# A state-space block and a gated feed-forward on one NeuronCore: diagonal products done two chunks at a time

## The chip, the cores and the metric

The kernel runs on one core of one Trainium2 chip. Its metric is the device time of one execution in microseconds. The core has TensorE (matrix products into eight PSUM banks), VectorE, ScalarE and GpSimd for element-wise work, and SyncE, which here issues nearly all DMAs. The engines run side by side and meet at semaphores.

## The reference, cut to what matters

The input is 1024 tokens of 512 features. A layer norm, a Mamba2 block with 128 heads of 64 channels, a residual add, then a SwiGLU feed-forward with its own norms. The change touches only the scan of the Mamba2 block, which works on 8 chunks of 128 tokens:

```python
Gm = jnp.einsum('bclhn,bcshn->bclsh', Cc, Bc)
M = Gm * Lmat.transpose(0, 2, 3, 4, 1)
Y_diag = jnp.einsum('bclsh,bcshp->bclhp', M, X)
B_decay = Bc * decay_states.transpose(0, 2, 3, 1)[..., None]
states = jnp.einsum('bclhn,bclhp->bchpn', B_decay, X)
...
new_states = jnp.einsum('bzjh,bzhpn->bjhpn', decay_chunk, states)
prev_states = new_states[:, :-1]
Y_off = jnp.einsum('bclhn,bchpn->bclhp', Cc, prev_states) * sdo[..., None]
y = (Y_diag + Y_off).reshape(b, L, H, P) + D_res
```

Per chunk there is a diagonal part (what the chunk's own tokens give each other, through a decay matrix and a masked product of C and B), an off-diagonal part (C times the state carried in) and the state handed on. The result is gated with silu of a projection, normed and projected back.

## The kernel before, in words

The 128 heads are done in 8 groups `J` of 16 heads, and each group in two halves `q` of 8 heads; a half is a call of `unit`. A half first projects its four tiles of 128 channels (`hs_tile`), convolves and transposes them, and starts on its gate projection, which is cut into eight halves of 512 tokens (`gate_half`, 12 matmuls of 128x512 each, through `project`, lines 60 to 62). Gate halves 0 to 2 come before the chunk loop; the dict `FOLLOW` says after which chunk each of the other five stands.

The chunk loop of a half (lines 1501 to 1532 on TensorE) does for each chunk `c`, in this order:

- `YO`: the off-diagonal product, C times the state (line 1508, bank 0), from chunk 1 on;
- `ST`: the chunk's contribution to the state (line 1516, bank 1), to chunk 6;
- the sums: `sum_decays` for chunk `c + 1` (line 1453, `D`, banks 2 and 3), two bf16 matmuls;
- `YD`: the diagonal product (line 1528, bank 7), eight matmuls with 64 columns of weights, the two heads of a pair to the two halves of the output partitions;
- perhaps a gate half.

The other engines follow it. ScalarE takes the absolute value of the sums (line 1078) and their exponential into `m_t[c % 2]` (line 1083). VectorE multiplies that by the masked C B product (`decay_products`, line 1227), which `YD` then reads; it forms `y_off` from `YO` (line 1277), the new state from `ST` and what GpSimd has decayed (line 1282, `carried`, line 1418), and adds `YD` (line 1287, semaphore `s_y1`) and `y_off` (line 1294, `s_y2`) to the output `hsc`. SyncE loads B, C and the masked product of a chunk in one DMA into `bcg[c % 2]` (`load_bcg`, line 975; 768 KB), two chunks ahead. Each engine runs its instructions in the order of the code; nothing is reordered by a scheduler.

After the two halves of a group come 16 steps of the output projection (lines 1538 to 1550), each 12 matmuls; step 0 writes banks 4 to 7 in turn.

Of the kernel before, what the change touches and what calls it, by code (L numbers as in the profile page):

```python
# [22 lines left out]
ALU = mybir.AluOpType  # L23
ACT = mybir.ActivationFunctionType

P = 128
# [22 lines left out]
def wait(eng, sem, value):  # L49

    if isinstance(value, int) and value <= 0:
        return
    eng.wait_ge(sem, value)
# [819 lines left out]
def heads(nc, a):  # L873
# [8 lines left out]
    with ctx:  # L882
# [3 lines left out]
        def sem(name):  # L886
            return ctx.enter_context(nc.semaphore("h_" + name))
# [18 lines left out]
        s_raw, s_cpar = a["hs_raw"], a["hs_cpar"]  # L906
        s_hi, s_lo, s_mm = a["hs_hi"], a["hs_lo"], a["hs_mm"]
        s_sums, s_nwt, s_dts = sem("sums"), sem("nwt"), sem("dts")
        s_bcg = [sem(f"bcg{s}") for s in range(2)]
        s_tap, s_taps = a["hs_tap"], a["hs_taps"]  # L910
        s_cv = s_taps[-1]
        s_silu, s_skip, s_tr, s_tev = sem("silu"), sem("skip"), sem("tr"), sem("tev")
# [12 lines left out]
        U = [banks(4, 2), banks(6, 2)]  # L925
        TR = banks(0, 2)
        GATE = [banks(4), banks(5)]
        D, YD, YO, ST = banks(2, 2), banks(7), banks(0), banks(1)
        EARLY = (0, 1, 2)
        FOLLOW = {0: 3, 1: 4, 3: 5, 5: 6, 6: 7}  # L930
        SPLIT = {0: 0, 4: 1, 7: 2}

        AHEAD = 6
# [32 lines left out]
        with nc.Block() as block:  # L966
            @block.sync
            def _(sp):
# [5 lines left out]

                def load_bcg(J, q, c):

                    wait(sp, s_yd, done8(J, q, max(c - 1, 0)))
                    sp.dma_start(bcg[c % 2][:, :, :, :], bcg_dram[c, :, UP * q:UP * q + UP, :, :])\
                      .then_inc(s_bcg[c % 2], 16)

                def load_ecs(J, q, c):

# [238 lines left out]
            def _(dve):  # L1221
                def decay_products(J, q, c):

                    dve.wait_ge(s_dexp, done8(J, q, c) + 1)
                    dve.wait_ge(s_bcg[c % 2], 16 * (8 * J + 4 * q + c // 2 + 1))
                    v = m_t[c % 2][:, :, :].rearrange("p r (i l) -> p r i l", i=UP)
                    dve.tensor_tensor(v, v, bcg[c % 2][:, :, 2, :].unsqueeze(1).to_broadcast([P, 2, UP, P]),  # L1227
                                      ALU.mult).then_inc(s_m, 1)
# [21 lines left out]
                def unit(J, q, started):  # L1250
                    first = UT * q
                    for i in range(UP):
                        m = tile4(J, q, i)
                        dve.wait_ge(s_tap, m + 1)
                        for s in range(1, TAPS):
                            if started and not i:
                                break
                            dve.scalar_tensor_tensor(hb[i % 2][:, s:], U[i % 2][:, :L - s],  # L1258
                                                     cpar[:, 4 * q + i, TAPS - 1 - s:TAPS - s],
                                                     hb[i % 2][:, s:], ALU.mult, ALU.add)\  # L1260
                               .then_inc(s_taps[s - 1], 1)
                            if s < TAPS - 1:
                                dve.wait_ge(s_taps[s - 1], m + 1)
                        split_lo(dve, J, first + i + 2)
                        if q:
                            gate_y(J, 0, i)
                    decay_products(J, q, 0)
                    split_lo(dve, J, first + UP + 2)
                    dve.wait_ge(s_skip, tile4(J, q, UP))
                    for c in range(NC):  # L1270
                        y = hsc[:, 4 * q:4 * q + UP, tok(c)]
                        if c:
                            dve.wait_ge(s_yo, done7(J, q, c))
                            loads = 4 * (2 * J + q) + c // 2 + 1 if c % 2 else 3 * (2 * J + q) + c // 2
                            dve.wait_ge(s_ecs[c % 2], 32 * loads)
                            wait(dve, s_y2, done7(J, q, c - 1))
                            dve.tensor_tensor(y_off[:, :], YO, edec[c % 2][:, :], ALU.mult).then_inc(s_t1, 1)
                        if c < NC - 1:
                            dve.wait_ge(s_s, done7(J, q, c + 1))
                            if c:  # L1280
                                dve.wait_ge(s_carry, done6(J, q, c))
                                ins = dve.tensor_tensor(state[(c + 1) % 2][:, :], carried[:, :], ST, ALU.add)
                            else:
                                ins = dve.tensor_copy(state[1][:, :], ST)
                            ins.then_inc(s_state, 1)
                        dve.wait_ge(s_yd, done8(J, q, c) + 1)
                        dve.tensor_tensor(y, y, YD.rearrange("p (i l) -> p i l", i=UP), ALU.add)\
                           .then_inc(s_y1, 1)
                        if c + 1 < NC:
                            decay_products(J, q, c + 1)  # L1290
                        if c:
                            dve.wait_ge(s_y1, done8(J, q, c) + 1)
                            dve.wait_ge(s_t1, done7(J, q, c))
                            dve.tensor_tensor(y, y, y_off[:, :].rearrange("p (i l) -> p i l", i=UP), ALU.add)\
                               .then_inc(s_y2, 1)
                        if c in SPLIT:
                            split_lo(dve, J, first + UP + 3 + SPLIT[c])
                        if q and c in (5, 6):
                            product_lo(J, c - 5)
# [135 lines left out]
            def _(pe):  # L1435
# [47 lines left out]
                def unit(J, q, started):  # L1483
# [14 lines left out]
                    gate_half(J, q, 1)  # L1498
                    transposes(J, q, 3)
                    gate_half(J, q, 2)  # L1500
                    for c in range(NC):
                        b, s = bcg[c % 2], c % 2
                        pe.wait_ge(s_bcg[s], 16 * (8 * J + 4 * q + c // 2 + 1))
                        if c:
                            pe.wait_ge(s_state, done7(J, q, c))
                            wait(pe, s_t1, done7(J, q, c - 1))
# [12 lines left out]
                        if c + 1 < NC:  # L1519
                            pe.wait_ge(s_dexp, done8(J, q, c) + 1)  # L1520
                            sum_decays(J, q, c + 1)
                        pe.wait_ge(s_m, done8(J, q, c) + 1)
                        if c:
                            pe.wait_ge(s_y1, done8(J, q, c))
                        for i in range(UP):
                            for r in range(2):
                                x0 = i * P + r * HD
                                last = pe.matmul(YD[r * HD:(r + 1) * HD, tok(i)], hst[:, c, x0:x0 + HD],  # L1528
                                                 m_t[s][:, r, tok(i)], start=True, stop=True)
                        last.then_inc(s_yd, 1)  # L1530
                        if c in FOLLOW:
                            gate_half(J, q, FOLLOW[c])

                def norm_group(J, started):
# [3 lines left out]
                    for k in range(2 * G):  # L1538
# [4 lines left out]
                        pe.wait_ge(s_glo, 16 * J + k + 1)  # L1543
                        pe.wait_ge(s_lo, JW * J + 2 * UT + k + 1)
                        for t in range(4):
                            if k == 0 and t == 3:
                                pe.wait_ge(s_y1, done8(J, 1, NC))
                            last = out_rows(pe, banks(4 - 4 * half + t), g_hi[k % 2], g_lo[k % 2],
                                            w_hi[k % 2], w_lo[k % 2], tok(t), i == 0, i == G - 1)
                        last.then_inc(s_mm, 1)  # L1550
# [316 lines left out]
```

## Time and profile before

| | before |
|---|---|
| median of 3 runs | 1974.6 us (1974.3 to 1975.12) |
| the profiled execution, own time | 1975.63 us |
| its span in the trace | 1973.8 us |
| mean granted TensorE clock | 0.992 of full |
| TensorE matmul busy | 1890.7 us (96%) |
| VectorE busy | 1386.8 us (70%) |
| ScalarE busy | 1100.9 us (56%) |
| GpSimd busy | 514.8 us (26%) |
| the 128 loads of `bcg` | 768.0 KB each, 5.0 us to landing in the median |

The span runs from the first to the last profiled instruction; 1.8 us of the execution lie outside it. Matmuls are pipelined: the time that one costs is the distance from its start to the next one's start, not its duration. An fp32 matmul of the program stands as two in the trace, so `YO` and `ST` are x8 there and `YD` is x16.

### The profile page before, as it was taken

To read this page: it belongs to the slowest core of one execution; us is meant where nothing else is said; L and a number is where in the kernel's file an instruction comes from. 1 tells how busy PE (TensorE), PEld (TensorE's weight loads), DVE (VectorE), ACT (ScalarE), POOL (GpSimd) and SP (SyncE) were. 2 spreads that over 40 slices of the span, in tenths; PEclk is the share of its full clock that TensorE was granted. 3 is DMA by queue.
4 is the path that set the end of the run, shared out by engine and by line. 5 is a ranking of instruction groups with operands and counts; after the bars stand their busy time and mean duration, and the time that the engine had idled before them with its cause. 6 is when DMAs were issued, how large, how long until landed. Compare 5 with 4: busy or idle time off the path is not lost. (4 is left out here: it accounts for less than half of the span.)

```text
span 1973.8 us, 29951 instructions
## 1 busy us (share of the span) xinstructions
PE 1890.7 (96%) x10834; PEld 1532.5 (78%) x10834; DVE 1386.8 (70%) x1644; ACT 1100.9 (56%) x1368; POOL 514.8 (26%) x369
## 2 busy tenths in 40 slices
PE   6798999999999999999999999999999999989997
PEld 5687877887788778877887788778877887767886
DVE  7765778577857785779577857786779677973236
ACT  4543676467645764576467646764676467653133
POOL 1340342034203420342044204320432043300001
PEclk9998999999999999999999999999999999989999
DMA  2365534342434343434343434343434443521122
GB/s 93 97 184 160 164 102 148 118 145 100 150 119 145 99 145 123 144 100 145 121 147 100 144 119 149 100 145 119 144 101 144 123 139 100 191 81 38 48 70 80
DMA packets 121791, 240.96 MB, mean 122 GB/s; under 512 B 18560, under 2 KB 45824, under 8 KB 121664
## 3 DMA queue, kind: packets, MB, share of 16 engines
q1 hardware_dynamic: 119280, 235.27, 37.9%
q0 software_dynamic: 2384, 3.94, 0.6%
q8 instruction: 87, 1.43, 0.3%
q14 instruction: 40, 0.33, 0.0%
HBM read 221.33 MB, written 17.83 MB: 121 GB/s over the span
## 5 line engine op out<-in xcount | busy, mean ns | idle before, releaser
L60 PE MATMUL psum<-xT_hi,w_hi 128*128 128x512 f32 x1256 | 515.1, 410 | 26.5 <-DVE w_lo L1055 10.4
L62 PE MATMUL psum<-xT_hi,w_lo 128*128 128x512 f32 x1256 | 495.1, 394 | 0.0
L61 PE MATMUL psum<-xT_lo,w_hi 128*128 128x512 f32 x1256 | 494.4, 394 | 0.0
L1407 POOL TENSOR_TENSOR hsc<-hb,cpar 128x1024 f32<-128x1024 f32 x64 | 137.4, 2146 | 887.2 <-ACT hb L1144 887.2
L1258 DVE SCALAR_TENSOR_TENSOR hb<-psum,cpar,hb 128x1023 f32<-128x1023 f32 x189 | 242.2, 1282 | 129.1 <-ACT hb L1125 124.6
L60 PEld LDWEIGHTS psum<-xT_hi,w_hi 128*128 128x128 f32 x1256 | 238.5, 190 | 98.1 <-issue 21.8
L62 PEld LDWEIGHTS psum<-xT_hi,w_lo 128*128 128x128 f32 x1256 | 238.3, 190 | 52.8
L61 PEld LDWEIGHTS psum<-xT_lo,w_hi 128*128 128x128 f32 x1256 | 239.0, 190 | 44.8
L1227 DVE TENSOR_TENSOR m_t<-m_t,bcg 128x1024 f32<-128x1024 f32 x128 | 186.3, 1455 | 92.1 <-ACT m_t L1083 91.3
L68 PE MATMUL psum<-w_hi,g_hi 128*128 128x512 f32 x512 | 205.2, 401 | 3.7 <-DVE g_lo L1311 2.9
L1078 ACT ACTIVATE psum<-psum 128x1024 f32<-128x1024 f32 x128 | 129.5, 1012 | 131.5 <-PE psum L1453 131.5
L70 PE MATMUL psum<-w_hi,g_lo 128*128 128x512 f32 x512 | 202.0, 395 | 0.0
L69 PE MATMUL psum<-w_lo,g_hi 128*128 128x512 f32 x512 | 201.9, 394 | 0.0
L1392 POOL TENSOR_TENSOR xdec<-rows_sb,dts 128x512 f32<-128x512 f32 x112 | 146.3, 1315 | 129.3 <-PE psum L1516 123.9
L1048 ACT ACTIVATE w_hi<-w_raw,nwt 128x512 fp32r<-128x512 f32 x128 | 92.4, 722 | 124.3 <-PE psum L70 123.7
L1059 DVE SCALAR_TENSOR_TENSOR w_lo<-w_raw,nwt,w_hi 128x512 fp32r<-128x512 f32 x128 | 95.8, 748 | 89.5 <-ACT w_hi L1048 89.4
L1096 ACT ACTIVATE gate<-psum 128x512 f32<-128x512 f32 x128 | 76.6, 598 | 135.7 <-PE psum L62 135.7
L1528 PEld LDWEIGHTS psum<-m_t,rows_sb 128*64 128x64 f32 x2048 | 109.2, 136 | 54.1 <-issue 30.5
L1083 ACT ACTIVATE m_t<-psum,ln_bound 128x1024 f32<-128x1024 f32 x128 | 142.8, 1115 | 10.6 <-ACT psum L1078 0.4
L1055 DVE TENSOR_TENSOR w_lo<-w_raw,w_hi 128x512 fp32r<-128x512 f32 x126 | 124.2, 986 | 32.8 <-ACT w_hi L1045 32.8
L1528 PE MATMUL psum<-m_t,rows_sb 128*64 128x128 f32 x2048 | 140.1, 279 | 3.0
L1125 ACT ACTIVATE hb<-psum,cpar 128x1024 f32<-128x1024 f32 x63 | 75.8, 1203 | 98.6 <-PE psum L62 85.5
(169 smaller groups left out, 3071.6 us busy)
## 6 DMA issues: line engine op xcount, KB each, us to landing
bcg<-bcg_scratch SPq DMA_DIRECT2D x128, 768.0 KB, 5.0
w_raw<-w_main SPq DMA_DIRECT2D x256, 256.0 KB, 2.7
edec<-ecs_scratch SPq DMA_DIRECT2D x224, 128.0 KB, 4.4
w_raw<-w_ffn SPq DMA_DIRECT2D x22, 256.0 KB, 2.6
w_raw<-w_down SPq DMA_DIRECT2D x22, 256.0 KB, 2.5
w_raw<-w_bcdt SPq DMA_DIRECT2D x17, 256.0 KB, 2.9
bcg_scratch<-hb SPq DMA_DIRECT2D x8, 512.0 KB, 3.4
bcg_scratch<-pb_st SPq DMA_DIRECT2D x8, 512.0 KB, 3.6
```

What stands on the lines that cost most here:

```text
L60: pe.matmul(out, w_hi[:, w], x_hi[:, kc, cols], start=(kc == 0), stop=False)
L61: pe.matmul(out, w_hi[:, w], x_lo[:, kc, cols], start=False, stop=False)
L62: last = pe.matmul(out, w_lo[:, w], x_hi[:, kc, cols], start=False, stop=(kc == KC - 1))
L68: pe.matmul(out, x_hi[:, rows], w_hi[:, :], start=first, stop=False)
L69: pe.matmul(out, x_hi[:, rows], w_lo[:, :], start=False, stop=False)
L70: return pe.matmul(out, x_lo[:, rows], w_hi[:, :], start=False, stop=final)
L1083: act.activation(m_t[c % 2][:, :, :], D.rearrange("p (r n) -> p r n", r=2), ACT.Exp, bias=a["ln_bound"][:, :], scale=-1.0).then_inc(s_dexp, 1)
L1227: dve.tensor_tensor(v, v, bcg[c % 2][:, :, 2, :].unsqueeze(1).to_broadcast([P, 2, UP, P]), ALU.mult).then_inc(s_m, 1)
L1258: dve.scalar_tensor_tensor(hb[i % 2][:, s:], U[i % 2][:, :L - s], cpar[:, 4 * q + i, TAPS - 1 - s:TAPS - s], hb[i % 2][:, s:], ALU.mult, A ...
L1392: pool.tensor_tensor(pairs(xdec[c % 2][:, :]), pairs(hst[:, c, :]), by_head(0, c, q), ALU.mult).then_inc(s_xdec, 1)
L1407: pool.tensor_tensor(hsc[:, 4 * q + i, :], hb[i % 2][:, :], cpar[:, 4 * q + i, TAPS + 1:TAPS + 2].to_broadcast([P, L]), ALU.mult).then_inc ...
L1528: last = pe.matmul(YD[r * HD:(r + 1) * HD, tok(i)], hst[:, c, x0:x0 + HD], m_t[s][:, r, tok(i)], start=True, stop=True)
```

## The change

Five things, all in `heads`:

- TensorE does `YD` no longer in every chunk. In each odd chunk it does that of the even chunk before and its own, one behind the other, into banks 6 and 7 (`diagonal`).
- `FOLLOW` is moved: gate halves 3, 4, 5, 6, 7 now stand after chunks 0, 1, 2, 4, 6 instead of 0, 1, 3, 5, 6.
- On VectorE the two adds of `YD` stand together in the odd chunk, after that chunk's `y_off` add.
- The load of a chunk is two DMAs: B and C (512 KB), which waits for the `ST` of two chunks before, and the masked product (256 KB), which waits for that chunk's `decay_products`. Each has its own semaphore (`s_bc`, `s_gd`). In DRAM the pieces that lie together are 1024 and 512 bytes instead of 6144.
- Step 0 of the output projection waits for the adds of both banks, at its third and its fourth tile.

```diff
-        D, YD, YO, ST = banks(2, 2), banks(7), banks(0), banks(1)
+        D, YD, YO, ST = banks(2, 2), [banks(6), banks(7)], banks(0), banks(1)
...
-        FOLLOW = {0: 3, 1: 4, 3: 5, 5: 6, 6: 7}
+        FOLLOW = {0: 3, 1: 4, 2: 5, 4: 6, 6: 7}
...
-                    wait(sp, s_yd, done8(J, q, max(c - 1, 0)))
-                    sp.dma_start(bcg[c % 2][:, :, :, :], bcg_dram[c, :, UP * q:UP * q + UP, :, :])\
-                      .then_inc(s_bcg[c % 2], 16)
+                    if c < 2:
+                        wait(sp, s_yd, done8(J, q, 0))
+                    else:
+                        sp.wait_ge(s_s, done7(J, q, c - 1))
+                    sp.dma_start(bcg[c % 2][:, :, 0:2, :], bcg_dram[c, :, UP * q:UP * q + UP, 0:2, :])\
+                      .then_inc(s_bc[c % 2], 16)
+                    if c >= 2:
+                        sp.wait_ge(s_m, done8(J, q, c - 1))
+                    sp.dma_start(bcg[c % 2][:, :, 2, :], bcg_dram[c, :, UP * q:UP * q + UP, 2, :])\
+                      .then_inc(s_gd[c % 2], 16)
...
+                    def diagonal(c):
+
+                        y = hsc[:, 4 * q:4 * q + UP, tok(c)]
+                        dve.wait_ge(s_yd, done8(J, q, c) + 1)
+                        wait(dve, s_y2, done7(J, q, c))
+                        dve.tensor_tensor(y, y, YD[c % 2].rearrange("p (i l) -> p i l", i=UP), ALU.add)\
+                           .then_inc(s_y1, 1)
...
-                        dve.wait_ge(s_yd, done8(J, q, c) + 1)
-                        dve.tensor_tensor(y, y, YD.rearrange("p (i l) -> p i l", i=UP), ALU.add)\
-                           .then_inc(s_y1, 1)
-                        if c + 1 < NC:
-                            decay_products(J, q, c + 1)
                         if c:
-                            dve.wait_ge(s_y1, done8(J, q, c) + 1)
                             dve.wait_ge(s_t1, done7(J, q, c))
...
+                        if c % 2:
+                            diagonal(c - 1)
+                            diagonal(c)
+                        if c + 1 < NC:
+                            decay_products(J, q, c + 1)
...
+                    def diagonal(c):
+
+                        pe.wait_ge(s_m, done8(J, q, c) + 1)
+                        if c >= 2:
+                            pe.wait_ge(s_y1, done8(J, q, c - 1))
+                        for i in range(UP):
+                            for r in range(2):
+                                x0 = i * P + r * HD
+                                last = pe.matmul(YD[c % 2][r * HD:(r + 1) * HD, tok(i)], hst[:, c, x0:x0 + HD],
+                                                 m_t[c % 2][:, r, tok(i)], start=True, stop=True)
+                        last.then_inc(s_yd, 1)
...
-                        pe.wait_ge(s_m, done8(J, q, c) + 1)
...
+                        if c % 2:
+                            diagonal(c - 1)
+                            diagonal(c)
                         if c in FOLLOW:
                             gate_half(J, q, FOLLOW[c])
...
-                            if k == 0 and t == 3:
-                                pe.wait_ge(s_y1, done8(J, 1, NC))
+                            if k == 0 and t >= 2:
+                                pe.wait_ge(s_y1, done8(J, 1, NC - 3 + t))
```

TensorE's row in chunks 2 and 3 of a half, before (`bcg,state` is `YO`, `xdec,bcg` is `ST`, `sums_mv,sums_st` the sums, `m_t,rows_sb` is `YD`; each gate half is 12 rows of lines 60 to 62, of which the first stands):

```order
L1508 MATMUL psum<-bcg0,state0 128x128 x4
L1516 MATMUL psum<-xdec0,bcg0 128x128 x4
L1453 MATMUL psum<-sums_mv,sums_st 128x512 x2
L1528 MATMUL psum<-m_t0,rows_sb 64x128 x8
L1508 MATMUL psum<-bcg1,state1 128x128 x4
L1516 MATMUL psum<-xdec1,bcg1 128x128 x4
L1453 MATMUL psum<-sums_mv,sums_st 128x512 x2
L1528 MATMUL psum<-m_t1,rows_sb 64x128 x8
L60 MATMUL psum<-xT_hi,w_hi0 128x512
...
L1508 MATMUL psum<-bcg0,state0 128x128 x4
```

The same place now:

```order
L1535 MATMUL psum<-bcg0,state0 128x128 x4
L1543 MATMUL psum<-xdec0,bcg0 128x128 x4
L1468 MATMUL psum<-sums_mv,sums_st 128x512 x2
L60 MATMUL psum<-xT_hi,w_hi0 128x512
...
L1535 MATMUL psum<-bcg1,state1 128x128 x4
L1543 MATMUL psum<-xdec1,bcg1 128x128 x4
L1468 MATMUL psum<-sums_mv,sums_st 128x512 x2
L1524 MATMUL psum<-m_t0,rows_sb 64x128 x8
L1524 MATMUL psum<-m_t1,rows_sb 64x128 x8
L1535 MATMUL psum<-bcg0,state0 128x128 x4
```

The gate half has moved from behind chunk 3 to between chunks 2 and 3, and chunk 2's `YD` from before it to behind chunk 3's sums, directly ahead of chunk 3's own.

VectorE's row over chunks 1 and 2, before (`y_off` from `YO`; `state` the new state; `hsc<-hsc,psum` the add of `YD`; `m_t` the product with the mask; `hsc<-hsc,y_off` the second add):

```order
L1277 TENSOR_TENSOR y_off<-psum,edec1 128x512
L1282 TENSOR_TENSOR state0<-carried,psum 128x512
L1287 TENSOR_TENSOR hsc<-hsc,psum 128x4x128
L1227 TENSOR_TENSOR m_t0<-m_t0,bcg0 128x1024
L1294 TENSOR_TENSOR hsc<-hsc,y_off 128x4x128
L1277 TENSOR_TENSOR y_off<-psum,edec0 128x512
L1282 TENSOR_TENSOR state1<-carried,psum 128x512
```

And now:

```order
L1293 TENSOR_TENSOR y_off<-psum,edec1 128x512
L1298 TENSOR_TENSOR state0<-carried,psum 128x512
L1304 TENSOR_TENSOR hsc<-hsc,y_off 128x4x128
L1283 TENSOR_TENSOR hsc<-hsc,psum 128x4x128 x2
L1235 TENSOR_TENSOR m_t0<-m_t0,bcg0 128x1024
L1293 TENSOR_TENSOR y_off<-psum,edec0 128x512
L1298 TENSOR_TENSOR state1<-carried,psum 128x512
```

The add of `YD` has left the even chunks; in the odd ones two stand together behind the `y_off` add, and the product with the mask for the next chunk comes after them.

## Rows read from the trace of the kernel before

**Rows 1.** The page: its head and part 1, busy time by engine.

```profile
span 1973.8 us, 29951 instructions
PE 1890.7 (96%) x10834; PEld 1532.5 (78%) x10834; DVE 1386.8 (70%) x1644; ACT 1100.9 (56%) x1368; POOL 514.8 (26%) x369
```

**Rows 2.** TensorE's waits: waiter, releaser, us in total, times, longest.

```profile
PE psum L1508 <- DVE state L1282: 5.5, 8, 0.7
...
PE psum L68 <- DVE g_lo L1311: 2.9, 8, 0.4
```

**Rows 3.** Busy time by stretch: sums over eight `q=0` loops, then `q=1`; one `q=1`.

```profile
sum 315.68, PE 313.66 PEld 255.90 DVE 250.51 ACT 163.72 POOL 112.91; mean PE 39.21 PEld 31.99 DVE 31.31 ACT 20.47 POOL 14.11
...
483.93:523.92 39.99, 39.19 (x315) 32.00 (x315) 33.73 (x40) 23.52 (x30) 20.44 (x14) 1.00 0.54 172
...
sum 319.96, PE 313.41 PEld 255.97 DVE 271.82 ACT 188.35 POOL 163.68; mean PE 39.18 PEld 32.00 DVE 33.98 ACT 23.54 POOL 20.46
```

**Rows 4.** TensorE's timeline, chunks 2 and 3: start us, duration, instruction, count.

```profile
421.92 0.59 PE L1453 MATMUL psum<-sums_mv,sums_st 128*128 128x512 bf16 x2
422.44 1.09 PE L1528 MATMUL psum<-m_t,rows_sb 128*64 128x128 f32 x16
423.47 1.16 PE L1508 MATMUL psum<-bcg,state 128*128 128x128 f32 x8
424.46 1.06 PE L1516 MATMUL psum<-xdec,bcg 128*128 128x128 f32 x8
425.36 0.59 PE L1453 MATMUL psum<-sums_mv,sums_st 128*128 128x512 bf16 x2
426.08 1.09 PE L1528 MATMUL psum<-m_t,rows_sb 128*64 128x128 f32 x16
427.10 0.50 PE L60 MATMUL psum<-xT_hi,w_hi 128*128 128x512 f32 x1
...
429.97 1.06 PE L1508 MATMUL psum<-bcg,state 128*128 128x128 f32 x8
```

**Rows 5.** TensorE's timeline ahead of the next loop: sums, then 12 projection matmuls.

```profile
466.11 0.59 PE L1453 MATMUL psum<-sums_mv,sums_st 128*128 128x512 bf16 x2
466.36 0.58 PE L60 MATMUL psum<-xT_hi,w_hi 128*128 128x512 f32 x1
...
469.31 0.39 PE L60 MATMUL psum<-xT_hi,w_hi 128*128 128x512 f32 x1
```

**Rows 6.** Timelines of ScalarE and VectorE at chunk 3; waits ahead of line 1528.

```profile
423.65 1.11 ACT L1083 ACTIVATE m_t<-psum,ln_bound 128x1024 f32<-128x1024 f32 x1
...
424.80 1.22 DVE L1227 TENSOR_TENSOR m_t<-m_t,bcg 128x1024 f32<-128x1024 f32 x1 [0.52 <-ACT m_t L1083]
...
  DVE m_t L1227: 21.7, 40
```

**Rows 7.** Timelines in the `q=1` loop, chunks 1 to 3: GpSimd, VectorE, TensorE.

```profile
492.86 1.51 POOL L1418 TENSOR_TENSOR carried<-state,dts 128x512 f32<-128x512 f32 x1
...
494.48 0.69 DVE L1282 TENSOR_TENSOR state<-carried,psum 128x512 f32<-128x512 f32 x1 [0.43 <-POOL carried L1418]
...
497.85 1.09 PE L1528 MATMUL psum<-m_t,rows_sb 128*64 128x128 f32 x16
499.61 1.13 PE L1508 MATMUL psum<-bcg,state 128*128 128x128 f32 x8 [0.67 <-DVE state L1282]
```

**Rows 8.** DMA issues, KB each and median landing; all `bcg` landings, shortest to longest.

```profile
bcg<-bcg_scratch SPq DMA_DIRECT2D x128, 768.0 KB, 5.0
...
bcg_scratch<-hb SPq DMA_DIRECT2D x8, 512.0 KB, 3.4
...
DMA to landing us min/median/max: 4.2/5.0/9.2
```

**Rows 9.** Timelines in the output projection, its third step: VectorE, TensorE.

```profile
529.38 0.68 DVE L1311 TENSOR_TENSOR g_lo<-hsc,g_hi 128x512 fp32r<-128x512 f32 x1
...
530.12 0.50 PE L68 MATMUL psum<-w_hi,g_hi 128*128 128x512 f32 x1 [0.38 <-DVE g_lo L1311]
```

More of the change, by code:

```diff
@@ L908, in heads @@
         s_sums, s_nwt, s_dts = sem("sums"), sem("nwt"), sem("dts")
-        s_bcg = [sem(f"bcg{s}") for s in range(2)]
+        s_bc = [sem(f"bc{s}") for s in range(2)]
+        s_gd = [sem(f"gd{s}") for s in range(2)]
         s_tap, s_taps = a["hs_tap"], a["hs_taps"]
@@ L1224, in decay_products @@
                     dve.wait_ge(s_dexp, done8(J, q, c) + 1)
-                    dve.wait_ge(s_bcg[c % 2], 16 * (8 * J + 4 * q + c // 2 + 1))
+                    dve.wait_ge(s_gd[c % 2], 16 * (8 * J + 4 * q + c // 2 + 1))
                     v = m_t[c % 2][:, :, :].rearrange("p r (i l) -> p r i l", i=UP)
@@ L1500, in unit @@
                     gate_half(J, q, 2)
+                    def diagonal(c):
[8 more added lines that the diff above has]
+                        last.then_inc(s_yd, 1)
                     for c in range(NC):
                         b, s = bcg[c % 2], c % 2
-                        pe.wait_ge(s_bcg[s], 16 * (8 * J + 4 * q + c // 2 + 1))
+                        pe.wait_ge(s_bc[s], 16 * (8 * J + 4 * q + c // 2 + 1))
                         if c:
@@ L1521, in unit @@
                             sum_decays(J, q, c + 1)
-                        pe.wait_ge(s_m, done8(J, q, c) + 1)
[L1523 to L1530, printed above, removed]
+                        if c % 2:
+                            diagonal(c - 1)
+                            diagonal(c)
                         if c in FOLLOW:
```

## The prediction

> **What bounds the kernel now.** I read the page's busy times first: TensorE is at 96% of the span, VectorE at 70%, nothing else near [rows 1]. The reader is to see that only what TensorE issues, or the gaps between its groups, can move the time. Its waits come second: two of them lie where the change works, the off-diagonal product waiting for the state (5.5 us in 8 waits, one per group of heads) and the output projection waiting for the low part of its input (2.9 us in 8) [rows 2]. Third, the busy times by stretch, with each chunk loop cut from its first `ST` to the end of its last `YD`: the eight loops of the first halves sum to 315.7 us, those of the second halves to 320.0, at full granted clock [rows 3]. So 636 of 1974 us are open to the change. Last, TensorE's timeline inside a loop, read by distances from start to start, since its busy share hides small gaps [rows 4].
>
> **Joins between kinds of matmul.** The same matmuls run before and after; what moves is which group follows which. In the loop [rows 4]: sums to `YD` 0.52 (421.92 to 422.44), `YD` itself 1.03, `YO` behind `YD` 0.99 but `ST` behind `YO` 0.90 for the same four matmuls, and `YD` to the end of a gate half behind it 1.02 + 2.87 (427.10 to 429.97). So `YO` pays about 0.09 for standing behind `YD`. Before, five gate halves stand behind a `YD`, and seven `YD` behind sums. Now four gate halves stand directly behind sums and four `YD` behind another `YD`, in place of four joins of sums to `YD` and four of `YD` to gate half; all other joins stay in number. Sums and gate half directly together are seen ahead of the next loop: 466.11 to 469.31 for the two sums matmuls and twelve of projection, 3.20 us [rows 5]. Before, the two pieces took 0.52 + 2.87 = 3.39. The gain is 0.19 a time, four times in each of 16 loops: 12.2 us.
>
> This holds the second `YD` to its bare 1.02. No row shows two behind one another; inside one group its matmuls alternate between the two halves of the output at an even pace (1.02 for 16), and a new group continues that alternation. Bounds: 0 and the 0.09 that another change of kind costs, times 64, 5.8 us. I take 0. The Trainium skill, TensorEngine Tiling, Key Properties, says that a change of tiling mode drains the engine while a change of tile does not; by that too the second group is free, which no run here shows yet.
>
> For the gain of 0.19 itself the bounds are 0 (a gate half as slow behind sums as behind `YD`) and 0.19.
>
> **The waits for the mask product.** In chunks 3 and 5, where no gate half stands ahead, sums to `YD` takes 0.72 (425.36 to 426.08) instead of 0.52 [rows 4]. The reason is on VectorE: the masked product runs from 424.80 for 1.22, to 426.02, right behind the exponential of 423.65 to 424.76 [rows 6]. From the sums' start (421.92) the chain takes 4.1 us and TensorE was there in 3.96. This stands twice in each first half and once in each second half, 24 times: 24 x 0.20 = 4.8 us. (The 40 waits in rows 6 are weight loads too, of which not all delay a matmul.) Now the tightest `YD` comes 3.20 + 0.90 + 0.90 + 0.52 + 1.02 = 6.5 us after its sums, with 2.4 to spare; all 4.8 goes.
>
> **The wait for the state.** In the second halves `YD` of chunk 2 starts at 497.85, and `YO` of chunk 3 at 499.61, 0.67 of it idle [rows 7]. There no gate half stands between, so `ST` to `YO` had 0.52 + 1.02 of cover. Now a gate half stands there, and where none does (chunks 3 to 4, 5 to 6) two `YD` give 0.52 + 2.05. Before, the state let `YO` start 499.61 - 497.85 + 0.52 = 2.3 us behind the `ST`, in the worst case; the smallest cover is now 2.57. I count 5.5 us, the whole of the row [rows 2]. What is late next: the state of chunk 2. GpSimd ends `carried` at 494.37 and VectorE the state at 495.17 [rows 7]. That part hangs on squares and not on TensorE, so it won't move. TensorE now arrives at 483.93 + 0.90 + 3.20 + 0.90 + 0.90 + 0.52 + 2.05 + 2.87 = 495.3. A margin of 0.1; if it fails, some 0.2 in each of 8 groups, 1.6 us.
>
> **The output projection.** Its third step waits 0.38 for VectorE's low part, which ends at 530.06 [rows 9]. Behind the last gate half TensorE now has one more `YD` (1.02) and VectorE one more add of 128x512, 0.68 as in the same row. So the wait shrinks by up to 0.34, 2.7 us in eight groups, and the row holds 2.9 at most [rows 2]. ScalarE's splits wait for TensorE's steps and come 1.0 later too, which can bring as long a wait in a later step: bounds of 2.9 gained and 2.4 lost (0.3 x 8). I take 1.5 us of gain. The new wait for bank 6 costs nothing: VectorE has four operations of 0.68 up to that add, 2.7 us, from about one microsecond behind the last gate half, and the third tile starts 4.4 behind it (0.90 + 2.05 + six projection matmuls, half of 2.87). If that cover went, it would cost the difference once per group.
>
> **Loads.** Each of the 128 loads of 768 KB becomes two, queued on SyncE between the loads of weights and decays. It has room: B and C are now asked for at the end of `ST` two chunks before, over 7.5 us ahead of their use, while a whole load lands in 5.0, the longest in 9.2 [rows 8]. Smaller pieces: the stores of 512 KB in 512-byte pieces land in 3.4 [rows 8]; I take as long as before, bounds 4.2 and 9.2. The mask is wanted by VectorE at least 0.52 + 2.05 + 0.99 + 0.90 + 0.52 + 2.4 = 7.4 us after it is asked for; TensorE stalls from about 9.5. So nothing. VectorE's count of instructions is unchanged, and the second loops keep it busy 34.0 of what becomes some 38.3 us [rows 3]; its slack is the thinnest cover here.
>
> The Trainium skill, DMA: Bandwidth & Descriptors, Rules for kernel authors, says to merge small transfers into one large one. That speaks against the split; by it both loads land later, and it is the slower rival below. The stores' 3.4 us against 5.0 for the larger load do not bear out a steep price.
>
> **Sum.** 12.2 + 4.8 + 5.5 + 1.5 = 24.0 us off the profiled execution of 1975.6 us (span 1973.8 [rows 1] and 1.8 around it): 1951.6. The median of the runs is 1.0 lower, so 1950.6. Check: a loop of a first half goes from 39.46 (315.68 / 8) to 39.46 - 0.76 - 0.40 = 38.3, of a second half from 40.0 to 38.3 too.
>
> **Rivals.**
> - *The joins give less.* What costs is the change from sums to anything, or from fp32 to the projection's type, and the second `YD` pays for its new bank. Then the 12.2 goes and up to 5.8 is paid: only 12 - 6 = 6 us of gain, 1969; half of it gives 1960. Against: 3.20 is measured, though ahead of other neighbours. Chance 0.13 for 1955 to 1970.
> - *VectorE takes over in the second halves.* It is busy 34.0 of 38.3 us, in order, with two adds now behind two `YD`, so the state and the mask products come late. About 0.7 us back per second half and the output projection's 0.3: 8 x 1.0 = 8 us, 1959. For: the margin of 0.1 at chunk 2. Against: from chunk 3 on every state has over half a microsecond. Chance 0.10.
> - *The mask loads land too late: slower.* The place is `decay_products`, the price what a landing takes beyond 9.5 us, in each of six chunks of 16 loops, 96 times. To lose the gain and 4 us more takes 28 / 96 = 0.3 us each, so a typical landing of 9.8; at 10 us, 1950.6 + 96 x 0.5 = 1999. For: 512-byte pieces, and the loop's DMA share already at 0.54 [rows 3]. Against: rows 8. Chance 0.06.
> - *The change doesn't do what it says*, because two `YD` just wait for each other's mask: 1974. Against: 2.4 us to spare. Chance 0.03.
>
> **How the numbers follow.** The forecast, 1946 to 1955 about 1950.6, has 0.66; a gain beyond it 0.02. The range that leaves out two in ten or less: 1945 to 1964, with most of the first two rivals inside. What this kernel's measurement can tell from no change is about 0.2%, 4 us; faster by more than that are the forecast and the first two rivals, 0.90 after 0.01 for a rest of them that ends close to no change; within it 0.04, slower 0.06.
>
> **What would show it.** Right: start-to-start distances of 3.2 for sums plus gate half and 2.05 for two `YD`; no 0.72 in the loop, no wait of `YO` for the state; loops of 38.3 us in both halves. Wrong: a `YD` whose second half starts later than 1.02 behind the first, a wait of `YO` for the state in chunk 2 of second halves, a wait of the masked product for a DMA, or longer waits of the output projection for VectorE.

## The result, and the profile after

The changed kernel takes 1943.8 us in the median of 4 runs (1942.3 to 1944.9) beside 1974.5 us for the kernel before: a ratio of 0.9844, with a 95% interval of 0.9833 to 0.9856, or 30.6 us less. The forecast was 1950.6, and its range ended at 1945.0, so the gain is 6.8 us larger than the forecast and 1.2 us beyond the range. The profiled execution took 1943.68 us, 31.95 less than the one before.

The page's head and busy times of the kernel after answer to [rows 1]:

```profile
span 1941.9 us, 30092 instructions
PE 1865.7 (96%) x10834; PEld 1537.0 (79%) x10834; DVE 1365.8 (70%) x1644; ACT 1099.7 (57%) x1368; POOL 543.8 (28%) x369
```

TensorE has as many matmuls as before and remains the bound at 96%. Its waits, answering to [rows 2], from the list of TensorE's waits (total us, times, longest):

```profile
PE psum L60 <- DVE w_lo L1063: 12.6, 17, 2.7
...
PE psum L68 <- DVE g_lo L1326: 2.4, 8, 0.3
```

The row of `YO` waiting for the state, 5.5 us before, is gone from the list. The wait of the output projection is 2.4 instead of 2.9. The first row was 10.4 before; it moves between 10.4 and 12.7 from kernel to kernel in what follows.

Busy time by stretch, each window a chunk loop from its first `ST` to the end of its last `YD`, first the eight loops of the first halves, then one of a second half (window and length, then PE, PEld, DVE, ACT, POOL, clock, DMA share, GB/s) and the eight of the second halves; [rows 3] had 315.68, 39.99 and 319.96:

```profile
sum 301.36, PE 301.36 PEld 259.19 DVE 242.70 ACT 163.54 POOL 126.55; mean PE 37.67 PEld 32.40 DVE 30.34 ACT 20.44 POOL 15.82
...
479.35:517.24 37.89, 37.89 (x315) 32.33 (x314) 32.73 (x40) 24.28 (x30) 22.40 (x14) 1.00 0.60 181
...
sum 303.10, PE 303.10 PEld 258.59 DVE 263.70 ACT 194.33 POOL 179.20; mean PE 37.89 PEld 32.32 DVE 32.96 ACT 24.29 POOL 22.40
```

The loops lose 14.3 and 16.9 us, 31.2 of the 31.9 us by which the span shrank. So nearly the whole gain lies in the loops, at the same clock (1.00 before and after); a loop takes 37.7 and 37.9 us where the forecast had 38.3. TensorE's timeline of chunks 2 and 3 of a first half shows which distance was not foreseen (start, duration, engine, line, operation; [rows 4] are the same chunks before):

```profile
418.75 0.59 PE L1468 MATMUL psum<-sums_mv,sums_st 128*128 128x512 bf16 x2
419.00 0.58 PE L60 MATMUL psum<-xT_hi,w_hi 128*128 128x512 f32 x1
...
421.95 1.06 PE L1535 MATMUL psum<-bcg,state 128*128 128x128 f32 x8
422.85 1.06 PE L1543 MATMUL psum<-xdec,bcg 128*128 128x128 f32 x8
423.74 0.59 PE L1468 MATMUL psum<-sums_mv,sums_st 128*128 128x512 bf16 x2
424.26 1.97 PE L1524 MATMUL psum<-m_t,rows_sb 128*64 128x128 f32 x32
426.16 1.16 PE L1535 MATMUL psum<-bcg,state 128*128 128x128 f32 x8
```

Sums with the gate half behind them take 421.95 - 418.75 = 3.20 us, as worked out. No `YD` stands 0.72 behind its sums any more; it is 0.52. But the two `YD` take 426.16 - 424.26 = 1.90 and not 2.05: 0.15 less, 64 times, is 9.6 us.

### The profile page after: what moved, and what is told of

It is laid out like the page before. It is cut to its first block and busy times, and to the rows that moved or that the text cites. A ratio compares the mean times of both kernels' runs of the same rounds, so it can differ in the third digit from the quotient of the medians.

```text
span 1941.9 us, 30092 instructions
## 1 busy us (share of the span) xinstructions
PE 1865.7 (96%) x10834; PEld 1537.0 (79%) x10834; DVE 1365.8 (70%) x1644; ACT 1099.7 (57%) x1368; POOL 543.8 (28%) x369
## 5 line engine op out<-in xcount | busy, mean ns | idle before, releaser
L1235 DVE TENSOR_TENSOR m_t<-m_t,bcg 128x1024 f32<-128x1024 f32 x128 | 171.0, 1336 | 111.8 <-ACT m_t L1091 111.8
L1433 POOL TENSOR_TENSOR carried<-state,dts 128x512 f32<-128x512 f32 x96 | 138.1, 1438 | 65.9 <-DVE state L1298 65.6
L1524 PE MATMUL psum<-m_t,rows_sb 128*64 128x128 f32 x2048 | 125.9, 276 | 0.0
```

The costliest lines, as they stand in the source:

```text
L1433: pool.tensor_tensor(pairs(carried[:, :]), pairs(state[c % 2][:, :]), by_head(1, c, q), ALU.mult).then_inc(s_carry, 1)
L1524: last = pe.matmul(YD[c % 2][r * HD:(r + 1) * HD, tok(i)], hst[:, c, x0:x0 + HD], m_t[c % 2][:, r, tok(i)], start=True, stop=True)
```

## Experiments

Two questions were open: where the 0.15 of the second `YD` comes from (that it stands directly behind another, that it has another bank, or that types no longer alternate), and whether the moved gate halves and the loads apart do anything of themselves. Where a kernel's profile stands below, its line numbers are its own, a few off those of the kernel after.

**The sums between the two `YD` (e1).** The kernel after, with one block moved:

```diff
+                        if c % 2:
+                            diagonal(c - 1)
                         if c + 1 < NC:
                             pe.wait_ge(s_dexp, done8(J, q, c) + 1)
                             sum_decays(J, q, c + 1)
                         if c % 2:
-                            diagonal(c - 1)
                             diagonal(c)
```

> The changed kernel, with the two matmuls of the sums put between the two diagonal products of an odd chunk; nothing else moves. Theory A (adjacency): a diagonal product costs 0.87 us bare and pays about 0.15 more inside its own group, and some 0.1 to 0.2 at its borders, each time the array goes from 128 columns of weights to 64 and back. Then each of the 64 pairs pays that once more, 0.25 to 0.35 us: 16 to 22 us over the changed kernel, 1960 to 1966. Theory B (the second product is quicker because it writes another bank, or because its weights lie ready): the order of the two does not matter, 1944. Theory C (the gain is waits that went): no wait comes back, 1944.

Measured: 1954.3 us, ratio to the kernel before 0.9889 (0.9872 to 0.9905), 10.5 us more than the kernel after. TensorE's timeline of the same two chunks:

```profile
423.96 1.06 PE L1543 MATMUL psum<-xdec,bcg 128*128 128x128 f32 x8
424.95 1.09 PE L1524 MATMUL psum<-m_t,rows_sb 128*64 128x128 f32 x16
425.98 0.60 PE L1468 MATMUL psum<-sums_mv,sums_st 128*128 128x512 bf16 x2
426.51 1.09 PE L1524 MATMUL psum<-m_t,rows_sb 128*64 128x128 f32 x16
427.54 1.16 PE L1535 MATMUL psum<-bcg,state 128*128 128x128 f32 x8
```

Apart, each `YD` takes 1.03 again, though the banks are still two. `ST` to `YD` is 0.99 where `ST` to sums is 0.89: both `ST` and `YD` are fp32, so what costs is the step from 128 to 64 columns of weights and not a change of type. (The narrow matmuls also write their output to two halves of the partitions in turn; no run separates that from the narrower weights.) From `ST` to the `YO` behind, two chunks' work takes 427.54 - 423.96 = 3.58 us instead of 426.16 - 422.85 = 3.31. The rise expected was too large: chunk 7 has no sums, so only three of a loop's four pairs are split, and in the second halves something comes back. The windows show it:

```profile
sum 307.12, PE 307.12 PEld 258.59 DVE 249.02 ACT 163.61 POOL 128.69; mean PE 38.39 PEld 32.32 DVE 31.13 ACT 20.45 POOL 16.09
...
sum 307.11, PE 307.11 PEld 258.56 DVE 268.30 ACT 194.40 POOL 180.77; mean PE 38.39 PEld 32.32 DVE 33.54 ACT 24.30 POOL 22.60
```

The first halves rise by 5.8 us, 0.24 for each of 24 split pairs (0.27 by the rows above, of which gate halves give a little back); the second halves only by 4.0, as TensorE now comes to chunk 2 late enough for its state (taken up in e6).

**Two banks alone (e7).** The kernel before, `YD` in turn into banks 6 and 7, one in every chunk as before:

```diff
-        D, YD, YO, ST = banks(2, 2), banks(7), banks(0), banks(1)
+        D, YD, YO, ST = banks(2, 2), [banks(6), banks(7)], banks(0), banks(1)
...
-                        if c:
-                            pe.wait_ge(s_y1, done8(J, q, c))
+                        if c >= 2:
+                            pe.wait_ge(s_y1, done8(J, q, c - 1))
...
```

The adds of `YD`, its matmuls and the waits of step 0 of the output projection follow the two banks.

> The kernel before, with the diagonal product of each chunk in turn in banks 6 and 7, so that it waits for the add of two chunks before instead of the last one; order and loads as before. Theory A: a diagonal product still comes in and goes out by itself, 1.02 us start to start; 1973 to 1975, no difference. Theory B (the other bank makes it quicker): 0.15 us in each of the 112 products that follow another in the same loop, 17 us: 1957.

Measured: 1976.2 us, ratio 1.0006 (0.9996 to 1.0015). Its timeline in a first half:

```profile
620.37 1.09 PE L1528 MATMUL psum<-m_t,rows_sb 128*64 128x128 f32 x16
621.39 1.16 PE L1508 MATMUL psum<-bcg,state 128*128 128x128 f32 x8
```

`YD` stays at 1.02. A second bank as such shortens nothing.

**Both `YD` in one bank (e8).** The kernel after, the second `YD` waiting until VectorE has added the first:

```diff
-        D, YD, YO, ST = banks(2, 2), [banks(6), banks(7)], banks(0), banks(1)
+        D, YD, YO, ST = banks(2, 2), [banks(7), banks(7)], banks(0), banks(1)
...
-                        if c >= 2:
-                            pe.wait_ge(s_y1, done8(J, q, c - 1))
+                        if c:
+                            pe.wait_ge(s_y1, done8(J, q, c))
```

> The changed kernel with both diagonal products of a pair in bank 7, so that the second waits until VectorE has added the first to the output. Theory A (the second bank is what lets the two stand behind one another): each of the 64 pairs waits for an add of 0.68 us and its way there and back, 0.9 us, and in places for VectorE's queue ahead of it: 58 us and more over the changed kernel, 2000 to 2015. If the add is hidden: 1944.

Measured: 2084.2 us in one run. From its list of TensorE's waits:

```profile
PE psum L1524 <- DVE hsc L1283: 112.2, 64, 5.2
```

The wait stands once in each pair, 1.75 us in the mean: 1.0 to 1.2 in the first halves, but 5.2 in the first pair of each second half. So the time rises more than was expected. The mean granted clock was 0.978 instead of 0.994, an estimated 0.016 x 1942 = 31 us more; 112 + 31 is about the 140 us over the kernel after. So the pair needs its second bank, though the bank gives no speed.

**The late gate halves alone (e2).** The kernel before with the new table:

```diff
-        FOLLOW = {0: 3, 1: 4, 3: 5, 5: 6, 6: 7}
+        FOLLOW = {0: 3, 1: 4, 2: 5, 4: 6, 6: 7}
```

> The kernel before, with only the places of the gate halves as in the changed kernel (after chunks 0, 1, 2, 4, 6). Theory A: the wait of the off-diagonal product for the state in chunk 3 of second halves goes (5.5 us), the waits of 0.2 us for the mask product move to chunks 4 and 6 and stand in both halves (32 instead of 24, 1.6 us more), no join between kinds of matmul is saved: 1970 to 1972. Theory C (the places of the gate halves carry the gain by their cover): 1955 or less.

Measured: 1973.3 us, ratio 0.9992 (0.9982 to 1.0001): no difference that can be told, and above the 1970 to 1972 that were expected. The wait of chunk 3 for the state is gone, but another row has come into the list of TensorE's waits:

```profile
PE psum L1508 <- issue: 4.6, 16, 0.3
```

It stands once in all 16 loops, at the `YO` of chunk 6, which has no gate half before it now. In the timeline of all engines there:

```profile
632.56 0.68 DVE L1055 TENSOR_TENSOR w_lo<-w_raw,w_hi 128x512 fp32r<-128x512 f32 x1
633.18 1.09 PE L1528 MATMUL psum<-m_t,rows_sb 128*64 128x128 f32 x16
633.76 0.67 DVE L1282 TENSOR_TENSOR state<-carried,psum 128x512 f32<-128x512 f32 x1
...
634.53 1.13 PE L1508 MATMUL psum<-bcg,state 128*128 128x128 f32 x8 [0.26 <-issue]
```

VectorE ends the state at 634.43, having split a weight first, and `YO` starts at 634.53. "issue" hides a late state here. One `YD` is too little cover; the kernel after has two in that place.

**The pairs with the old table (e3).** The kernel after, its table set back:

```diff
-        FOLLOW = {0: 3, 1: 4, 2: 5, 4: 6, 6: 7}
+        FOLLOW = {0: 3, 1: 4, 3: 5, 5: 6, 6: 7}
```

> The changed kernel, with the gate halves at their old places (after chunks 0, 1, 3, 5, 6). Then nothing but the sums stands between a state contribution and the off-diagonal product of chunks 3 and 5. Theory A: the joins of the pairs stay saved (0.15 a pair), half of the gate halves stand behind a diagonal product again (2 x 0.18 x 16 = 5.8 us), and TensorE waits for the state and for the exponential there, about 0.6 to 0.8 us in 32 places, 20 to 26 us: 1968 to 1976. If the pairs alone made the gain, with cover from elsewhere: 1944 to 1950.

Measured: 1978.9 us, ratio 1.0016 (1.0007 to 1.0026), 35 us more than the kernel after. From its waits, and from TensorE's timeline in chunks 2 and 3 of a second half:

```profile
PE psum L1535 <- DVE state L1298: 14.8, 8, 1.9
...
PE psum L1535 <- issue: 9.5, 24, 0.4
```

```profile
695.72 0.59 PE L1468 MATMUL psum<-sums_mv,sums_st 128*128 128x512 bf16 x2
698.17 1.13 PE L1535 MATMUL psum<-bcg,state 128*128 128x128 f32 x8 [1.85 <-DVE state L1298]
```

After an even chunk nothing stands between the sums and the next `YO`, not even a `YD`, and TensorE waits 1.85 for the state, eight times. The two rows sum to 24.3 us. The loops, from first `ST` to last `YD`, take 36.5 us more than those of the kernel after, 11.0 in the first halves and 25.5 in the second, so the whole loss lies in them. The expected 5.8 us for gate halves behind a `YD` is too much: two in a loop cost 0.19 more there than behind sums, but the `YO` behind such a gate half saves the 0.10 that it pays directly behind a `YD`, which leaves an estimated 2 x 16 x 0.09 = 2.9. Some 9 us of the 36.5 were not followed. The pairs alone give back all that they gain: the late gate half is their cover.

**Loads apart, alone (e5).** The kernel before with the two DMAs of the kernel after, waits included:

```diff
-                    wait(sp, s_yd, done8(J, q, max(c - 1, 0)))
-                    sp.dma_start(bcg[c % 2][:, :, :, :], bcg_dram[c, :, UP * q:UP * q + UP, :, :])\
-                      .then_inc(s_bcg[c % 2], 16)
+                    if c < 2:
+                        wait(sp, s_yd, done8(J, q, 0))
+                    else:
+                        sp.wait_ge(s_s, done7(J, q, c - 1))
+                    sp.dma_start(bcg[c % 2][:, :, 0:2, :], bcg_dram[c, :, UP * q:UP * q + UP, 0:2, :])\
+                      .then_inc(s_bc[c % 2], 16)
...
```

> The kernel before, with the loads taken apart and waiting as in the changed kernel, nothing else. Theory A: no wait for a load stood on TensorE's path, 1974 to 1976, no difference. If loads were late before: 1970 or less; if smaller pieces cost: over 1980.

Measured: 1974.9 us, ratio 1.0002 (0.9992 to 1.0011). Neither the pieces nor the earlier asking moves the kernel before.

**One load in the kernel after (e9, e4, e10).** Three ways to load the 768 KB at once. e9 asks at the point of the kernel before, when the `YD` of the chunk is done:

```diff
...
-                        sp.wait_ge(s_s, done7(J, q, c - 1))
-                    sp.dma_start(bcg[c % 2][:, :, 0:2, :], bcg_dram[c, :, UP * q:UP * q + UP, 0:2, :])\
+                    wait(sp, s_yd, done8(J, q, max(c - 1, 0)))
+                    sp.dma_start(bcg[c % 2][:, :, :, :], bcg_dram[c, :, UP * q:UP * q + UP, :, :])\
...
```

> The changed kernel, with one DMA of 768 KB that waits, as before the change, for the diagonal product of two chunks before. That product of an even chunk now comes only in the odd chunk behind it. Theory A (an earlier point of asking is what the pairs need): chunks 4 and 6 wait for a landing of 5.0 us with 0.9 of cover, 4.2 each, chunk 2 with a gate half more, 1.3; 9.7 us in 16 loops, 155 us: about 2100. If the loads have room anyway: 1944 to 1950.

e4 asks when VectorE has the state of that chunk:

```diff
-                        sp.wait_ge(s_s, done7(J, q, c - 1))
-                    sp.dma_start(bcg[c % 2][:, :, 0:2, :], bcg_dram[c, :, UP * q:UP * q + UP, 0:2, :])\
+                        sp.wait_ge(s_state, done7(J, q, c - 1))
+                    sp.dma_start(bcg[c % 2][:, :, :, :], bcg_dram[c, :, UP * q:UP * q + UP, :, :])\
...
```

> The changed kernel, with B, C and the mask in one DMA of 768 KB again, asked for when the state behind the last user's chunk is formed, which also stands behind the mask's last use. Theory A: the load is asked for about 1 us later than B and C are in the changed kernel and still lands (5 us) before its use 7.7 us after the state contribution: 1942 to 1946, no difference. If taking the loads apart is itself worth something: 1950 or more.

e10 asks behind `ST` again, with the load of the decays, which waits for `y_off`, put ahead of it in SyncE's order; for chunk 2, which has no such load ahead, it waits for the state as e4 does:

```diff
+                    elif c == 2:
+                        sp.wait_ge(s_state, done7(J, q, 1))
...
-                    sp.dma_start(bcg[c % 2][:, :, 0:2, :], bcg_dram[c, :, UP * q:UP * q + UP, 0:2, :])\
+                    sp.dma_start(bcg[c % 2][:, :, :, :], bcg_dram[c, :, UP * q:UP * q + UP, :, :])\
...
-                        load_bcg(J, q, c + 2)
                         if c:
                             load_ecs(J, q, c + 2)
+                        load_bcg(J, q, c + 2)
...
```

> The changed kernel with one load of 768 KB, as in the run with one load, but asked for when the off-diagonal add's input (y_off) and the state contribution of two chunks before are both done, instead of when the state is formed; the load of the decays goes ahead of it. Theory A (the one load is late because its point of asking hangs on VectorE, which is late in chunk 2 of second halves): it is asked for 0.6 us earlier, the waits for the load (7.9 us in 9 places before) shrink by that, about 5 us: 1946 to 1950, and first halves show none. Theory B (larger pieces or one queue entry make the landing itself slower): 1953 as before.

Measured: e9 2168.5 us in one run; e4 1952.9, ratio 0.9884 (0.9868 to 0.9901); e10 1958.0, ratio 0.9908 (0.9889 to 0.9926), its runs from 1951.6 to 1968.0 with the profiled one the longest. The row of each list of TensorE's waits, e9, e4, e10:

```profile
PE psum L1528 <- DMA bcg<-bcg_scratch: 150.1, 48, 5.4
```

```profile
PE psum L1531 <- DMA bcg<-bcg_scratch: 7.9, 9, 1.7
```

```profile
PE psum L1533 <- DMA bcg<-bcg_scratch: 15.9, 16, 2.3
```

The kernel after has no such row. e4 was expected to be as fast as the kernel after, and e10 to be faster than e4; neither is. The timelines tell when the load was asked for (SPq is SyncE's DMA issue); all three show the load for chunk 4 in a second half. In e4, with `YO` of two chunks later as the last row:

```profile
881.40 0.59 PE L1464 MATMUL psum<-sums_mv,sums_st 128*128 128x512 bf16 x2
...
883.08 0.67 DVE L1294 TENSOR_TENSOR state<-carried,psum 128x512 f32<-128x512 f32 x1
883.77 0.33 SPq L982 DMA_DIRECT2D bcg<-bcg_scratch  x1
...
889.94 0.82 PE L1531 MATMUL psum<-bcg,state 128*128 128x128 f32 x5 [1.05 <-DMA bcg<-bcg_scratch]
```

In e10:

```profile
493.53 0.60 PE L1466 MATMUL psum<-sums_mv,sums_st 128*128 128x512 bf16 x2
495.44 1.13 SPq L991 DMA_DIRECT2D edec<-ecs_scratch  x2
496.68 0.52 SPq L984 DMA_DIRECT2D bcg<-bcg_scratch  x1
```

In the kernel after:

```profile
492.56 0.59 PE L1468 MATMUL psum<-sums_mv,sums_st 128*128 128x512 bf16 x2
492.75 0.37 SPq L982 DMA_DIRECT2D bcg<-bcg_scratch  x1
493.73 0.37 SPq L986 DMA_DIRECT2D bcg<-bcg_scratch  x1
```

`ST` ends where the sums start. From there B and C are asked for after 0.2 us in the kernel after and the mask after 1.2, the one load after 2.4 in e4 and 3.2 in e10, where the decays' wait and their 1.13 us of issue stand ahead. The load for chunk 3 of a second half is asked for later still, 5.3 us behind its sums in e4 and 5.6 in e10. The waits rise in that order: none, 7.9, 15.9. Nearly all of this time stands in the second halves, at chunks 3, 4 and 7. e4's 7.9 are most of its 9.1 us over the kernel after; the profiled execution of e10 is 24 us over it, of which the list shows 15.9.

The landing differs too. A load of e10 lands in 4.9 us in the median of all, but the one shown of e4 took some 6.1 from 883.77 to the `YO` that it released at 889.94, and this load of the second halves takes 6.0 in the median, in e4 and in e10. Why was not followed.

e9 asks 6.6 us behind the sums for the even chunks, behind the pair, which comes a chunk late for them. Its 150 us of waits are close to the 155 expected; its mean clock was 0.954 instead of 0.994, an estimated 0.04 x 1942 = 78 us more, together about the 225 over the kernel after.

So a late point of asking costs: one load has to wait for VectorE's reading of the masked product as well as for `ST`, while B and C apart need only the `ST`. That the loads must be apart is not shown. In the first halves of e4 the one load for chunks 3 to 7 is asked for 0.9 to 1.5 us behind the sums, and TensorE waits for it 0.6 us in all; in the kernel after the mask of these chunks is asked for 0.6 to 1.2 us behind them. One load that waits for `ST` and for `decay_products` could be asked for there, and was not run.

**GpSimd's carry ahead of the squares (e6).** The kernel after, with GpSimd's order changed in chunks 0 and 1 of the second halves:

```diff
-                        if q and c < 2:
-                            add_squares(J, c + 2)
...
+                        if q and c < 2:
+                            add_squares(J, c + 2)
```

The call moves from ahead of `carried` (line 1433) to behind it.

> The changed kernel, with GpSimd's decay of the state (carried) ahead of its sums of squares in chunks 0 and 1 of the second halves. Theory A: the wait of 0.2 us for the state of chunk 2, which stands in each second half of the changed kernel, hangs on those squares; it goes, loops of second halves take 37.67 instead of 37.89: 1.7 us, 1941 to 1943. If VectorE, not GpSimd, held that state: 1944.

Measured: 1942.9 us (1942.4 to 1945.7), ratio 0.9836 (0.9819 to 0.9852); against the kernel after, 1943.8, the ranges overlap, so the whole time tells nothing. The loops do. First the kernel after at chunk 2 of a second half, all engines, then the loops of e6:

```profile
484.99 3.34 POOL L1413 TENSOR_TENSOR sq_acc<-sq_acc,gate 128x1024 f32<-128x1024 f32 x1
...
486.03 2.85 DVE L1063 TENSOR_TENSOR w_lo<-w_raw,w_hi 128x512 fp32r<-128x512 f32 x1
...
488.30 1.51 POOL L1433 TENSOR_TENSOR carried<-state,dts 128x512 f32<-128x512 f32 x1
...
489.91 0.69 DVE L1298 TENSOR_TENSOR state<-carried,psum 128x512 f32<-128x512 f32 x1 [0.42 <-POOL carried L1433]
...
490.70 1.13 PE L1535 MATMUL psum<-bcg,state 128*128 128x128 f32 x8
```

```profile
sum 301.63, PE 301.63 PEld 259.24 DVE 265.06 ACT 194.42 POOL 178.51; mean PE 37.70 PEld 32.40 DVE 33.13 ACT 24.30 POOL 22.31
```

The chain is squares, `carried`, state, `YO`. With `carried` ahead the second halves take 301.6 us instead of 303.1, as much as the first halves (301.4): the 1.5 us are the wait at chunk 2.

## Why the prediction missed, step by step

- **The second `YD`: the step that failed.** The prediction held it "to its bare 1.02" and wrote: "Bounds: 0 and the 0.09 that another change of kind costs, times 64, 5.8 us. I take 0." The bare duration is not 1.02. Two together take 1.90, so the second costs 0.87 to 0.88 (0.109 for each pair of matmuls), and 0.15 of the 1.02 is paid for going into the 64-column product and out of it. The even pace was read from the group's total, not from its single starts. These stand in the trace of the kernel before: in a lone `YD` the second pair of matmuls starts 0.160 us behind the first, each further one 0.110 behind the one ahead, and the group behind it 0.210 behind the last; where two `YD` stand together, the steps between are all 0.110. That is 64 x 0.15 = 9.6 us, and it had only a loss as its other bound, so the range's low end lay too high. e1 shows that it hangs on standing together, e7 that it is not the bank. Going in and out once costs about 0.34 us in all where a `YO` stands behind: 0.09 ahead (`ST` to `YD` 0.99, not 0.90), 0.15 within, 0.10 on the `YO` (0.99, not 0.89). Sums behind it show no such 0.10, so that one more time costs 0.27 in e1.
- The Trainium skill, TensorEngine Tiling (Array Packing), Key Properties, says that changing the tiling mode drains TensorE while changing the tile does not. The trace agrees in kind, with 1.90 together and 2 x 1.03 apart; the prediction drew from it that the second is free of a drain, but not that the lone one it was measured by contains one.
- **Joins of the gate half: right in size.** 3.20 us for sums and gate half, 0.19 saved, 64 times: 12.2 us. The prediction did not see that this term and the one above are one thing: a loop goes into the narrow product and out of it four times instead of eight, and 0.19 and 0.15 make up the 0.34.
- **Waits for the mask product: right.** Sums to `YD` is 0.52 in the chunks where it was 0.72: 4.8 us.
- **The wait for the state: right but for its margin.** The 5.5 us at chunk 3 went. The margin of 0.1 at chunk 2 failed, which the prediction priced at 1.6 us; the second halves take 303.1 - 301.4 = 1.7 us more than the first. The shorter `YD` pair also brings TensorE there 0.15 earlier than it worked out.
- **The output projection: half right.** 0.5 us went (2.9 to 2.4) and not 1.5; within its bounds.
- **Loads: right on the time, for this kernel.** Nothing was lost by them. The slower rival, which the prediction leaned on the Trainium skill (DMA: Bandwidth & Descriptors, Rules for kernel authors), did not come: that row speaks of transfers under 64 KB, and the loads of 512 and 256 KB landed in 4.0 and 4.5 us against 5.0 for the whole. That the pair needs an earlier point of asking than the old one, the prediction did not say; e9 is the price.

Sum: 12.2 + 9.6 + 4.8 + 5.5 - 1.7 + 0.5 = 30.9, beside 30.6 by the medians and 31.95 by the profiled executions. Of the 31.95, the windows put 31.2 into the loops, for which the terms give 30.4, and the list of waits 0.5 into the output projection.

## What to carry to other kernels

Put matmul groups of one weight width directly behind one another: a lone narrow group pays on its way in, inside itself and on the group behind, so its duration in a trace is not its bare price, and single starts within a group should be read before a bound is set at zero. A gain of that kind needs its companions: here the pair, the work put between as cover, the second bank and the earlier point of asking for loads each do nothing or harm alone. When a wait disappears, work out the next latest arrival at every place, since a margin of 0.1 us is none.

## What the runs showed of the hardware

- The cost of a lone 64-column group lies partly inside it: 1.03 us alone, 0.87 behind another. bf16 sums and the projection's matmuls, both 128 columns wide, follow each other with next to nothing between: 3.20 us for 14.
- VectorE's split of a 128x512 weight, which reads two tiles of SBUF, takes 0.68 to 0.69 us in 94 of 126 times, also in the 8 in which GpSimd begins an instruction behind its start. In the 32 in which a GpSimd instruction is running when it starts, it ends 0.55 us behind the end of that one. At 486.03 that is the squares, and the split takes 2.85 (488.88 and 488.33). In e6, with `carried` in the place of the squares, the same split takes 1.54:

```profile
485.18 2.04 POOL L1431 TENSOR_TENSOR carried<-state,dts 128x512 f32<-128x512 f32 x1
...
486.22 1.54 DVE L1063 TENSOR_TENSOR w_lo<-w_raw,w_hi 128x512 fp32r<-128x512 f32 x1
```

  So the split waits for the end of the GpSimd instruction that runs when it starts, and what stands on GpSimd sets how long. The Trainium skill, SBUF — State Buffer, SBUF: two separate sides, says that VectorE and GpSimd share a port pair that one of them holds for a whole instruction; the rows agree.
- Loads in smaller pieces nearly double the packets of the page, and cost nothing here (e5); the DMA share of a second-half loop rises from 0.54 [rows 3] to 0.60. The kernel after, from the page (packets and sizes; KB of one load and median us to landing):

```profile
DMA packets 238529, 240.98 MB, mean 124 GB/s; under 512 B 20609, under 2 KB 178945, under 8 KB 238401
...
bcg<-bcg_scratch SPq DMA_DIRECT2D x128, 512.0 KB, 4.0
bcg<-bcg_scratch SPq DMA_DIRECT2D x128, 256.0 KB, 4.5
```

Before it was 121,791 packets, and 5.0 us for a whole load [rows 8]. Each of the two loads lands sooner than the whole one did; the second, of a third of the bytes, is asked for while the first is on its way.
